# Flamingo cross-attention layer: x only centred for q, the first eight heads' stacks filled from SBUF, later q and k parts made among the heads

### Which function is being tuned?

```python
# per core: x 256x512, ctx 256x256, pos 256x2; H=32 heads of 16, I=1408
x = x + tanh(g_xattn) * attn(layernorm(x), ctx)
#   q = ln(x) @ Wq; k, v = split(ctx @ Wkv); q, k = axial rope(q), rope(k)
#   w = softmax(q k^T / 4); attn = (w v) @ Wout + bout
x = x + tanh(g_ffn) * ffn(layernorm(x))
#   qlinear(qx, W): rows of W[:, idx] scaled by their own maxima and rounded to fp8 steps
#   t = silu(qlinear(gate)) * qlinear(up); y = qlinear(t, w_down)
```

### What was edited?

x is only centred before it is turned and projected for q; 1/std is spread over the partitions by a matmul and multiplied into a second pair of rope tables. Two of the operations on the tables move from GpSimd to VectorE. Weights are laid out by partition on the host, and wk and wq come in two halves. Features are ordered in groups of eight heads: group 0 is copied from the parts in SBUF straight into the stacks, by 12 DMAs each from SyncE and ScalarE; groups 1 to 3 still go through DRAM, in 36 reloads of 64 KB. Parts now lie in dT and guT. The first and second parts of the second half are made within the head loop. The waits of the w_down loads on heads are gone, and the slots of the weight units move.

```diff
-MAX_AT = [-8, -7, 0, 3, 6, 6, 10, 11, 16, 19, 22, 25, 25, 33, 38]
+MAX_AT = [-8, -5, 0, 3, 6, 8, 11, 13, 17, 19, 22, 25, 25, 31, 38]
-STEP_AT = [-6, 0, 4, 7, 11, 11, 15, 17, 23, 24, 27, 29, 35, 39, 42]
+STEP_AT = [-5, 0, 4, 8, 10, 13, 15, 19, 23, 23, 24, 28, 34, 39, 42]
-TURN_AT = [1, 6, 9, 10, 16, 18, 20, 23, 26, 30, 33, 35, 36, 48, 57]
+TURN_AT = [5, 7, 8, 13, 16, 18, 20, 23, 26, 28, 33, 35, 36, 41, 48]
 ... (INVERT_AT, SCALE_AT, SUM_AT likewise)
-DOWN_HEADS = (16, 21, 21)
+FIRSTS, RESTS, SECONDS = {0: "k", 2: "q"}, {1: "k", 3: "q"}, {1: "k", 3: "q"}
+        parts = {c: [parts_of(guT[:, :, I - 2 * N:], n), parts_of(dT, n)] for n, c in enumerate("kq")}
+        def direct_moves(c, part, m):
+            for term in terms_of(C_TERMS[c], part):
+                row = term * HD + m * HALF
+                yield stack[c][row:row + HALF, 0:GROUP_HEADS], parts[c][0][0:GROUP_ROWS, part, m]
 # SyncE
-            sp.dma_start(wkv_sb[:, :, 0:D], a["wkv"]...).then_inc(wk_in, 16)
-            sp.dma_start(wq_sb[:], a["wq"]...).then_inc(wq_in, 16)
+            for half in range(HALVES):
+                sp.dma_start(halves(wk_sb, half), a["wk"][half]).then_inc(wk_in[half], 16)
+                sp.dma_start(halves(wq_sb[:].rearrange("p k n -> p (k n)"), half), a["wq"][half]).then_inc(wq_in[half], 16)
+            def move(c, part):
+                sp.wait_ge(split[c][0], WRITTEN[part])
+                for dst, src in direct_moves(c, part, 0):
+                    sp.dma_start(dst, src).then_inc(stacked[c][0], 16)
+            for c in "kq": for part in range(PARTS): move(c, part)
+            save k 1, save q 1, fan_out k 1, save k 2, fan_out q 1, save k 3, save q 2, save q 3   (each for all parts)
             load_down(0)
-            fan_quad(3)
+            fan_group(2)
             sp.dma_start(wout_sb ...)
-            for quad in range(4, QUADS):
-                fan_quad(quad)
-            for n, head in enumerate(DOWN_HEADS):
-                sp.wait_ge(max_done, head)
-                load_down(n + 1)
+            fan_group(3)
+            load_down(1)
+            load_down(2)
+            load_down(3)
 # GpSimd
-            whole_turns (two tensor_scalar) and tables - whole_turns; gather(1)
 ...
             third_part("k", 0)
             gather(2)
-            third_part("k", 1)
             gather(3)
             quantise(0)
+            third_part("k", 1)
+            quantise(1)
             third_part("q", 1)
 # ScalarE
+            table of Sin; copy_x(0); tables = Sin(...); table of Sqrt; roots(0); copy_x(1)
-            first_part, second_part of k 0, q 0, k 1, q 1
+            first_part("k", 0)
+            move("k", 0)
+            second_part("k", 0)
+            move("k", 1)
+            move("k", 2)
+            ... (the same for q)
-                parts_here = {0: saved["k"][0] + saved["k"][1], 2: saved["q"][0], 4: saved["q"][1]}.get(head, [])
-                    for done in parts_here: act.wait_ge(done, 16)
+                if s in FIRSTS:
+                    first_part(FIRSTS[s], 1)
                 if s >= LAG and s % 2 == 0:
                     exponentials(s - LAG)
+                if s in SECONDS:
+                    second_part(SECONDS[s], 1)
 # VectorE
-            LN steps 0 to 7 and (x - mean) * rstd of both tiles; weights(-8); rope("k", 0)
+            centre(0)                      # statistics and x - mean
+            whole_turns, tables - whole_turns
+            centre(1)
+            LN steps 2 to 7 of both tiles
+            spread(0)                      # ident * rstd
+            spread(1)
+            rope("k", 0)
+            nc.vector.tensor_tensor(q_tables[:], tables[:], ps[:, SPREAD_BANK, 0:N]..., ALU.mult).then_inc(q_tables_set, 1)
+            first_rest("k", 0)
+            weights(-8)
             rope("q", 0)
 ...
-            first_rest("k", 1)
             rope("q", 1)
-            first_rest("q", 1)
+                if s in RESTS:             # within the head loop
+                    first_rest(RESTS[s], 1)
 # TensorE
+            turn_x(0); project k 0 pair 0; turn_x(1); project k 0 pair 1; project q 0 pair 0
+            nc.tensor.matmul(ps[:, SPREAD_BANK, 0:N], all_ones, spread_rows, start=True, stop=True).then_inc(spread_full, 1)
+            project q 0 pair 1; k 1; q 1; v
-                    if s % QUAD == 0:
+                    if s % GROUP_HEADS == 0:
                         for c in "qk":
-                            pe.wait_ge(stacked[c][s // QUAD], 16 * TERMS)
+                            group = s // GROUP_HEADS
+                            pe.wait_ge(stacked[c][group], 16 * TERMS * (1 if group else 2))
```

More of the change, by code:

```diff
@@ L61 @@
 GROUP_COLS = 2 * QUAD * HD
+GROUP_HEADS = 8
+GROUPS = H // GROUP_HEADS
+GROUP_ROWS = GROUP_HEADS * HALF
+assert GROUP_ROWS * 2 == P
 assert GROUP_COLS == P
@@ L183, in flamingo_layer, with parts_of @@
         pT = sb("pT", [P, 2 * QUAD, QT, N])
-        parts_space = pT[:].rearrange("p h t n -> p (h t n)").bitcast(BF16)
-        parts = parts_space[:, 0:2 * HALVES * PARTS * 2 * N].rearrange("p (c half a m n) -> p c half a m n", c=2, half=HALVES, a=PARTS, m=2)
-        parts = {"k": parts[:, 0], "q": parts[:, 1]}
+        dT = sb("dT", [P, IK, D], BF16)
+        guT = sb("guT", [P, 2 * DK, I], BF16)
+        def parts_of(block, first):
+            return block[:, 0:2 * PARTS, first * N:(first + 1) * N].rearrange("p (a m) n -> p a m n", m=2)
+        parts = {c: [parts_of(guT[:, :, I - 2 * N:], n), parts_of(dT, n)] for n, c in enumerate("kq")}
         negmax = sb("negmax", [P, QUAD, QT], BF16)
@@ L255, in flamingo_layer @@
         x_in = [sem(f"x_in{t}") for t in range(QT)]
-        ctx_in, wk_in, wq_in, wv_in, wout_in = (sem(n + "_in") for n in ("ctx", "wk", "wq", "wv", "wout"))
+        ctx_in, wv_in, wout_in = (sem(n + "_in") for n in ("ctx", "wv", "wout"))
+        wk_in = [sem(f"wk_in{half}") for half in range(HALVES)]
+        wq_in = [sem(f"wq_in{half}") for half in range(HALVES)]
         pos_in, idx_in, gate_in, bout_in = sem("pos_in"), sem("idx_in"), sem("gate_in"), sem("bout_in")
@@ L270, in flamingo_layer @@
         split = {c: [sem(f"{c}_split{half}") for half in range(HALVES)] for c in "qk"}
-        saved = {c: [[sem(f"{c}_saved{half}{part}") for part in range(PARTS)] for half in range(HALVES)] for c in "qk"}
-        stacked = {c: [sem(f"{c}_stacked{quad}") for quad in range(QUADS)] for c in "qk"}
+        saved = {c: [[]] + [[sem(f"{c}_saved{group}{part}") for part in range(PARTS)] for group in range(1, GROUPS)] for c in "qk"}
+        stacked = {c: [sem(f"{c}_stacked{group}") for group in range(GROUPS)] for c in "qk"}
         s_full, max_done, st_full, exp_done = sem("s_full"), sem("max_done"), sem("st_full"), sem("exp_done")
@@ L355, in layer_norm, with halves @@
             done.then_inc(ln_done[n][t], 1)
[L357 to L360, removed]
+        WRITTEN = (1, 3, 4)
+        def direct_moves(c, part, m):
+            for term in terms_of(C_TERMS[c], part):
+                row = term * HD + m * HALF
+                yield stack[c][row:row + HALF, 0:GROUP_HEADS], parts[c][0][0:GROUP_ROWS, part, m]
+        def halves(columns, half):
+            width = columns.shape[1] // HALVES
+            return columns[:, half * width:(half + 1) * width]
         block = ctx.enter_context(nc.Block())
@@ L375, in load_down, with save @@
                 sp.dma_start(d_rows[n], a["w_down"][n * P:(n + 1) * P, :]).then_inc(d_in[n], 16)
-            WRITTEN = (1, 3, 4)
-            def save(c, half, part):
+            def save(c, group, part):
+                half, place = divmod(group, 2)
                 sp.wait_ge(split[c][half], WRITTEN[part])
[L383 to L389, removed]
-                for term in terms_of(C_TERMS[c], part):
-                    dst = stack[c][term * HD:(term + 1) * HD, quad * QUAD:(quad + 1) * QUAD].rearrange("d hh n -> d (hh n)")
-                    sp.dma_start(dst, src).then_inc(stacked[c][quad], 16)
@@ L394, in fan_quad, with fan_out @@
-            def fan_quad(quad):
+                sp.dma_start(scratch[c][group, part].rearrange("m p n -> p m n"),
+                             parts[c][half][place * GROUP_ROWS:(place + 1) * GROUP_ROWS, part]).then_inc(saved[c][group][part], 16)
+            def fan_out(c, group, part):
+                sp.wait_ge(saved[c][group][part], 16)
+                src = scratch[c][group, part].rearrange("m (j hh) n -> (m j) (hh n)", hh=GROUP_HEADS)
+                for term in terms_of(C_TERMS[c], part):
+                    dst = stack[c][term * HD:(term + 1) * HD, group * GROUP_HEADS:(group + 1) * GROUP_HEADS].rearrange("d hh n -> d (hh n)")
+                    sp.dma_start(dst, src).then_inc(stacked[c][group], 16)
@@ L395, in fan_quad, with fan_group @@
+            def move(c, part):
+                sp.wait_ge(split[c][0], WRITTEN[part])
+                for dst, src in direct_moves(c, part, 0):
```

(119 more changed lines are left out.)

151 lines of the change are left out of this document (73 added, 78 removed).

### What does the profiler show before the change?

One profiled execution on the slowest core, in us unless ns is written; L12 is line 12 of the kernel. 1 busy time (PEld: TensorE's weight loads), 2 busy tenths in 40 slices (PEclk: granted clock), 3 DMA queues, 4 the chain that ended last, 5 costly groups with the idle time before them and its releaser, 6 DMA issues.

```text
span 161.3 us, 2874 instructions; the slowest of 8 cores (155.4 to 161.3 us)
## 1 busy us (share of the span) xinstructions
PE 113.5 (70%) x748; PEld 76.4 (47%) x748; DVE 123.9 (77%) x225; ACT 84.6 (52%) x136; POOL 70.9 (44%) x54
## 2 busy tenths in 40 slices
PE   4919699818168975869677529698956798648691
PEld 4817587216044644545545214464426753438370
DVE  1672779937839598989960299999799989999963
ACT  3230453275703897687873307949927751765210
POOL 2680050385525243275591006475533239966600
PEclk9985799985555697899996956999998799987999
DMA  4899347498999999987839940000002900000002
GB/s 122 147 255 351 135 98 237 70 153 166 246 112 146 231 179 274 193 93 184 215 62 226 270 186 2 4 0 4 2 0 65 358 4 0 0 6 0 0 30 100
DMA packets 12023, 19.86 MB, mean 123 GB/s; under 512 B 2638, under 2 KB 6120, under 8 KB 12009
## 3 DMA queue, kind: packets, MB, share of 16 engines
q1 hardware_dynamic: 9721, 13.00, 35.2%
q0 software_dynamic: 1584, 5.77, 14.1%
q10 hardware_dynamic: 704, 0.92, 1.9%
HBM read 17.57 MB, written 2.11 MB: 122 GB/s over the span
## 4 chain that ended last, share of the span: by engine, by line
SPq 32%; issue 18%; DVE 15%; DMA 14%; PE 14%; ACT 2%; POOL 2%; DVEq 1%; ACTq 0%; POOLq 0%
SPq L392 29%; DMA wkv_sb<-in_wkv 6%; DMA d_rows<-in_w_down 4%; DMA k_scratch<-pT 4%; PE ps L1020 4%; PE ps L1126 3%; PE ps L1027 2%; DVE negmax L809 2%; SPq L383 2%; POOL q_stack L508 2%; DVE gu_rows L983 1%; PE ps L1191 1%; DVE k_stack L901 1%; DVE gu_rows L715 1%; DVE w_step L708 1%
## 5 line engine op out<-in xcount | busy, mean ns | idle before, releaser
L479 POOL TENSOR_TENSOR w_q<-gu_rows,w_step 128x1024 bf16<-128x1024 f32 x11 | 24.3, 2206 | 35.7 <-DVE gu_rows L715 33.3
L1063 PE MATMUL ps<-k_stack,q_stack 96*128 96x256 bf16 x64 | 13.0, 340 | 17.5 <-DMA q_stack<-q_scratch 9.9
L809 DVE TENSOR_REDUCE negmax<-ps 128x4 bf16<-128x1024 f32 x16 | 19.4, 1216 | 6.6 <-PE ps L1063 6.6
L613 ACT ACTIVATE pT<-ps 128x1024 f32<-128x1024 f32 x16 | 16.4, 1022 | 15.6 <-PE ps L1079 15.6
L1011 PE MATMUL ps<-ident_bf,w_q 128*128 128x128 bf16 x132 | 11.9, 242 | 11.4 <-ACT guT L544 5.3
L1011 PEld LDWEIGHTS ps<-ident_bf,w_q 128*128 128x128 bf16 x132 | 9.3, 108 | 18.1 <-issue 17.8
L715 DVE SCALAR_TENSOR_TENSOR gu_rows<-gu_rows,w_factor,w_step 128x512 f32<-128x512 f32 x22 | 16.9, 785 | 0.7 <-issue 0.2
L699 DVE TENSOR_REDUCE w_amax<-gu_rows 128x2 f32<-128x1024 f32 x11 | 13.3, 1213 | 5.0 <-DMA gu_rows<-in_w_gu,idx_sb 5.0
L1020 PE MATMUL ps<-ident 128*128 128x128 f32 x76 | 14.7, 377 | 3.2 <-POOL ident_bf L447 2.3
L1063 PEld LDWEIGHTS ps<-k_stack,q_stack 96*128 96x128 bf16 x64 | 6.3, 114 | 21.8 <-issue 20.4
L455 POOL DMA_INDIRECT gu_rows<-in_w_gu,idx_sb x11 | 12.1, 1103 | 8.9 <-POOL w_q L479 5.4
(11 more groups left out here) (124 smaller groups left out, 232.7 us busy)
## 6 DMA issues: line engine op xcount, KB each, us to landing
k_stack<-k_scratch SPq DMA_DIRECT2D x48, 32.0 KB, 5.1
q_stack<-q_scratch SPq DMA_DIRECT2D x48, 32.0 KB, 4.4
d_rows<-in_w_down SPq DMA_DIRECT2D x2, 704.0 KB, 7.9
rope_space<-in_w_down SPq DMA_DIRECT2D x2, 704.0 KB, 9.4
wq_sb<-in_wq SPq DMA_DIRECT2D x1, 1024.0 KB, 15.7
wout_sb<-in_wout SPq DMA_DIRECT2D x1, 1024.0 KB, 10.2
k_scratch<-pT SPq DMA_DIRECT2D x6, 128.0 KB, 5.0
q_scratch<-pT SPq DMA_DIRECT2D x6, 128.0 KB, 4.6
```

The source lines that it names most:

```text
L479: nc.gpsimd.tensor_tensor(unit_cols(u, w_q), unit_rows(u).rearrange("p w d -> p (w d)"), unit_steps(u), ALU.subtract).then_inc(w_quant, 1)
L613: nc.scalar.activation(pT[:, first:first + 2], ps[:, T_BANK:T_BANK + 2].rearrange("p m (k n) -> p m k n", n=N), ACT.Exp, scale=HD ** -0.5) ...
L809: nc.vector.tensor_reduce(negmax[:, s % QUAD:s % QUAD + 2].rearrange("p m t -> p (m t)"), ps[:, S_BANK:S_BANK + 2].rearrange("p m (t n) -> ...
L1063: mm = nc.tensor.matmul(ps[:, S_BANK + head % 2, t * N:(t + 1) * N], stack["q"][0:ROWS, head, t * P:(t + 1) * P], stack["k"][0:ROWS, head, ...
```

### What were the times without the change?

| what | value |
|---|---|
| time, median of 3 runs | 166.8 us (164.51 to 166.83) |
| the profiled execution | time 162.76 us, span 161.3 us on its slowest core (155.4 to 161.3) |
| VectorE busy | 123.9 us, 77% |
| PE busy | 113.5 us, 70% |
| ScalarE, GpSimd busy | 84.6 us (52%), 70.9 us (44%) |
| DMA | 19.86 MB in 12023 packets, mean 123 GB/s |

### What was expected?

Bound: a latency chain until the first logits, then VectorE wherever fed. First maximum at 31 us, 71 us to the residual at 102, tail 41.9: span 144, profiled about 145.5, forecast 150 us for unprofiled runs, range 144 to 157.

### What happened to the run time?

New time over old: 0.9481, so faster.

The kernel after took 156.3 us (154.27 to 158.19, 10 runs) against 164.55 us for the kernel before (162.91 to 166.84, 10 runs): ratio 0.9481, 95% interval 0.9428 to 0.9535. A second set of runs gave 0.9463 (0.9388 to 0.9538). It is 5% faster; 150 us had been forecast, with a range of 144 to 157. In some executions the cores of one die show a lower granted clock than those of the other and the time is some per cent longer; such executions, and any over 1.5% above the fastest of the same kernel, count in the medians and ranges of times but not in the ratios.

The account below looks back on a forecast made before the run.

Parts of the forecast that it names:

- the shorter issue queue on SyncE: Before the w_down rows: 36 reloads of twice the size instead of 96 in one queue should close VectorE's hole there.
- The start: Up to the first heads: first logits at about 28 us, first maximum at about 31, 6 us earlier.
- q's last part at 25 us: Before the first logits: last q part at about 25 us, from counting VectorE's instructions in their new order.
- ScalarE issuing between its steps: First heads: direct moves partly issued by ScalarE hold up second parts, later parts starve head 16: 168 us; slower 0.02.
- the halved weight loads: At the start: k and q weight loads are halved so that the first half lands sooner; no separate size given.
- The heads: First maximum to residual: VectorE's work of 64.6 us plus 1.4 for two remainders takes 71 us.
- the share of the densest stretch: In the heads: VectorE is busy at the share of its dense stretch, 15.77/17, from 64 to 81 us before.
- The sum: Whole kernel: residual at 102 us instead of 119.4, plus the tail: span 144, about 145.5 us by the profiled run.
- The tail: From the residual to the end: stays at 41.9 us.
- The 4 us added for unprofiled runs: On the total: unprofiled runs lie up to 4 us above the profiled one, so 150 us instead of about 145.5.

### Why the forecast of the direction was right and the time 6 us short

**The main cause of the 5% (156.3 us against 164.55) is the shorter issue queue on SyncE.** In the kernel before, 96 stack reloads of 32 KB (0.41 us to issue each in the median, the first at 21.5 us and the last at 84.2, 52 us of the queue's timeline) stood ahead of the second w_down load, and VectorE then waited 7.25 us in the median core for it. The change makes them 36 reloads of 64 KB, each issued in 0.41 to 0.42 us in the median all the same, 20 us of the timeline, and the load goes out at 66.4 us instead of 84.7. With that one load issued 14 us earlier and nothing else changed, the kernel before took 0.963 of its time (157.0 us against 163.0) and its residual came at 110.35 instead of 117.05 us, 6.7 of the 8.35 us by which the whole change moves it; the stretch from first maximum to residual, 80.75 us in the median core, became 75.3, and it is 75.55 in the kernel after. With the reloads of the kernel after cut in two (72 issues), that stretch was back at 81.05 us and the time at 0.983 of before. The forecast had this step, and it held.

The Trainium skill, page "Perfetto Trace Analysis", section "What 'DMA-bound' means", lists the issuing engine's sequencer track, solid with DMA slices, as a bound of its own. The trace of the kernel before agrees: SyncE issued almost without a gap from 28.1 to 84.7 us (core 0).

**The start: the forecast put the first logits at 28 us and the first maximum at 31; they came at 31.85 and 33.8.** This is the step that failed. The forecast placed q's last part at 25 us by counting VectorE's instructions alone; in the median core it was written at 27.5 us (26.7 to 28.2), and the first logits followed 4.3 us later where 3 had been allowed. The term that was mis-sized is the issuing of the 24 direct moves, taken as if it ran beside the other work: one takes 0.61 us on SyncE and 0.70 to 0.72 on ScalarE (medians), and the 6 that ScalarE issues for k leave it 5.1 us in two gaps without work of its own before it can cast q's first part. The count also left out that VectorE waits in this chain for the first gather (3.28 us on core 6). On cores 1 and 7 of the kernel after q's first part waited for the last of k's moves, on core 6 for q's rope, behind that gather.

Two runs part the causes. With the row maximum that waited for the gather taken out of the way, q's rope began 3 us earlier and neither q's last part (27.2 us) nor the first logits moved. With k's stacks also sent through DRAM, so that ScalarE issued 6 moves instead of 12, q's last part was written at 24.8 us, but the first logits came at 34.85, behind the round trip of k. So that fewer issues alone would bring the first logits to 28 us is not shown. The forecast had named ScalarE issuing between its steps as the way to a slower kernel; it did cost, about 2.4 us in q's parts, not the whole gain. The direct copies still bring the start forward: with group 0 sent through DRAM the first logits came at 34.7 us, no earlier than before the change, though the residual came only 1.25 us later. k's projection began at 9.5 us in the median core instead of 11.0, as forecast of the halved weight loads, though no run takes those out alone. The centring does not carry the start: with x normalised in full the first logits came at 30.8 us.

The Trainium skill, page "DMA: Bandwidth & Descriptors", section "Issuing engines are not separate DMA queues", says that issuing from several engines saves only the sequencer's time, "which is usually small relative to the DMA itself". A single reload of the kernel before agrees (0.41 us to issue, 4.4 to 5.1 us from issue to landing, medians); it was 96 of them in one queue, and 12 moves between ScalarE's own steps, that made the sequencer's time count.

**The heads: the forecast took VectorE's work over the share of the densest stretch, 0.93.** Its work was sized well (66 us forecast, 66.9 measured), but the share reached is 66.9/75.55 = 0.89. Of the 8.6 us in which it does not work, 3.7 in the mean of the cores, and up to 7.4, are waits for gathers and 2.3 waits for logits: w_down, wout and 24 reloads of 64 KB now go out between 51 and 66 us, at a DMA share of 0.87 on core 6, in the same stretch as the gathers. With wout loaded 18 us earlier those waits fell from 3.2 to 0.6 us, those for PE grew from 1.3 to 3.6, and the time was no better (0.959 of the kernel before, against 0.946 for the kernel after in the same set of runs). So the waits follow the traffic that the shorter queue packs closer; moving one load did not remove them. The moved slots of the weight units and the parts made among the heads were not taken out one by one.

**The sum.** The residual was forecast at 102 us and came at 108.7 in the median core: 2.8 us late from the start, about 4.5 from the longer stretch. The tail was right (41.9 forecast, 41.7 on core 0 and 42.8 on core 6). The span was forecast at 144 us; the cores took 149.9 to 155.7. The forecast's terms were those of the slowest core, and on the slowest core of the kernel after (6) they missed by 3.3 us at the start, 7.6 in the heads, 7.2 of them waits for gathers, and 0.9 in the tail. The 4 us added for unprofiled runs above the profiled one did not appear (156.3 against 157.44) and hid part of the miss: without them the same sum gives 145.5 us, 11 below the measured time. That 156.3 lies inside the forecast range, 0.7 us from its end, is therefore partly luck, and the gain was 8.25 us where 166.8 to 150, twice as much, had been forecast. What the centring costs or brings in time stays open.

### What carries over to other kernels?

Count the issues in a DMA queue, not only its bytes: 96 reloads of 0.41 us each in the median took 52 us of an in-order queue, a delay for whatever stands behind them, and a late load whose buffer is already free is the cheapest thing to move. Charge a DMA that an engine issues between its own instructions to that engine's chain, at its measured issue time. When a hole closes, take the neighbours' transfers as closer too, and forecast with the mean share of fed stretches rather than with the best one.

### What did the runs show of the hardware?

A reload of 64 KB took as long to issue as one of 32 KB (0.41 to 0.42 us in the median), and the same bytes took 38.3 us of SyncE's timeline in 72 reloads and 19.1 in 36 (core 0 of each). A copy of 32 KB from SBUF to SBUF, from 64 partitions in 512 B rows onto 8 partitions, took 0.61 us on SyncE and 0.70 us on ScalarE, up to 1.23 us. With k's first stacks sent through DRAM beside q's direct copies, k's third part (64 KB) took 6.8 to 7.3 us from the issue of its save to its landing on cores 0 to 3, where the median of all of that kernel's k saves was 2.3 to 2.9 us; why is not settled.
